# The edge-count stage of a graph network: self loops, mask and in-degrees made by other engines, and x loaded during the stage

### What does this kernel compute?

```python
def _rgcn_conv(x, src, dst, etype, W, root, b):
    seg = dst * num_rel + etype
    sums = jax.ops.segment_sum(x[src], seg, num_segments=num_nodes * num_rel)
    cnt = jax.ops.segment_sum(jnp.ones((src.shape[0],)), seg, num_segments=num_nodes * num_rel)
    mean = (sums / jnp.maximum(cnt, 1.0)[:, None]).reshape(num_nodes, num_rel, -1)
    return jnp.einsum('nri,rio->no', mean, W) + x @ root + b
...
ei = _add_self_loops(edge_index, n)           # graph attention: every node is its own neighbour too
src, dst = (ei[0], ei[1])
e = jax.nn.leaky_relu(alpha_src[src] + alpha_dst[dst], 0.2)
m = jax.ops.segment_max(e, dst, num_segments=n)
...
x = x + _L0_gnn_ref(_layernorm(x, axis=-1), edge_index, edge_type_8, ...)
```

### What does the change do?

- Self loops: for each block TensorE adds the right 8 columns of the identity by one more product into the block's accumulator (c == 0), so that GpSimd adds nothing.
- Mask: TensorE transposes the all-edge counts themselves (float32, 128x128 each), and ScalarE's eviction makes the mask as Relu(1e35 - 1e35 * count). It is now positive, and the later user subtracts it.
- GpSimd has only the constants to make; the low part of the root weights is made on VectorE in one instruction after batch 10, and ScalarE makes the high part from the raw weights in one step instead of two.
- In-degrees: 8 products a block over ten blocks instead of 80 products at once; VectorE takes them a batch later. The transposes stand at blocks 7, 10 and 13 of a round instead of 7, 9 and 11.
- The ring of one-hot tiles has twelve groups instead of six.
- x is loaded on SyncE's queue during the stage, ahead of the records of batch 4, and the layer norm behind loads nothing. The stage for inputs that this path does not fit (`loops_phase`, not run here) gets the same load and the same sign of the mask.

```diff
@@ -286,13 +286,13 @@
 def adjacency_phase(nc, edge_dram, starts, flag, ident, ident_h, c_dram, ctot_dram, no_edge_dram, inv_dram, root, ready,
-                    most_dram):
+                    most_dram, rows, x):
     with Phase(nc, "adj") as ph:
-        GROUPS, HOT, BATCH = 3, 6, 8
+        GROUPS, HOT, BATCH = 3, 12, 8
         PER, SETS = P // SMALL, 3
         ROWS = R + 1
         HALF = NT // 2
...
         relation = ph.sb("relation", [P, R, R], F16)
         stage = ph.sb("stage", [P, 2, NT, R, P], F16)
         stage_all = ph.sb("stage_all", [P, 2, NT, P])
-        none = ph.sb("none", [P, 2, NT, P], F16)
+        mask = ph.sb("mask", [P, 1])
         none_turned = ph.sb("none_turned", [P, 2, NP])
         least = ph.sb("least", [R, NP])
         inverse = ph.sb("inverse", [R, NP])
         acc = ph.ps("acc", [P, SETS, 2, 512])
         degree = ph.ps("degree", [R, P])
         turned = ph.ps("turned", [P, 512])
-        ids_made, batch_made, hot_made, products, staged, looped, none_made = (ph.sem(x) for x in (
-            "ids_made", "batch_made", "hot_made", "products", "staged", "looped", "none_made"))
+        ids_made, batch_made, hot_made, products, staged = (ph.sem(x) for x in (
+            "ids_made", "batch_made", "hot_made", "products", "staged"))
         degrees, degrees_taken, inverted, turned_s, turned_out, inv_out = (ph.sem(x) for x in (
             "degrees", "degrees_taken", "inverted", "turned", "turned_out", "inv_out"))
         rec_in = [ph.sem(f"rec_in{k}") for k in range(2)]
         stored, all_out, none_out = ([ph.sem(f"{x}{k}") for k in range(2)] for x in ("stored", "all_out", "none_out"))
+        x_in, cleared = ph.sem("x_in"), ph.sem("cleared")
         w_hi, w_lo, w_raw, powers = ready
         most, most_row = ph.sb("most", [P, 1]), ph.sb("most_row", [P, P])
         top, scale = ph.sb("top", [P, 1]), ph.sb("scale", [P, 1])
-        root_in, most_made, most_out, most_in, scaling, w_scaled, w_hi_made = (ph.sem(x) for x in (
-            "root_in", "most_made", "most_out", "most_in", "scaling", "w_scaled", "w_hi_made"))
+        root_in, most_made, most_out, most_in, scaling, w_hi_made = (ph.sem(x) for x in (
+            "root_in", "most_made", "most_out", "most_in", "scaling", "w_hi_made"))
         rounds = SMALL_BLOCKS // PER
         THIRDS = [(0, 4), (4, 4), (8, 2)]
 
...
                 def run():
                     for b in range(SMALL_BLOCKS):
                         k = b // BATCH
+                        if b == 4 * BATCH:
+                            sp.dma_start(rows[:, 0:NT - 1, :], x[0:(NT - 1) * P, :].rearrange("(t p) d -> p t d", p=P))\
+                                .then_inc(x_in, 16)
+                            sp.wait_ge(cleared, 1)
+                            sp.dma_start(rows[0:LAST, NT - 1, :], x[(NT - 1) * P:N, :]).then_inc(x_in, 16)
                         if k >= 2:
 
                             sp.wait_ge(batch_made, k - 1)
...
                         sp.dma_start(rec[:, b % (2 * BATCH), :, :].rearrange("p a b -> p (a b)"),
                                      edge_dram[bass.ds(start * 4, SMALL_GROUP * 4)].rearrange("(p n) -> p n", p=P))\
                             .then_inc(rec_in[k % 2], 16)
+                    sp.wait_ge(x_in, 32)
                 where_flag(sp, flag, run, False)
 
             @block.gpsimd
...
                     pool.memset(base[:, :, 0:1], 0.0).then_inc(ids_made, 1)
                     for r in range(R):
                         pool.memset(relation[:, r, r:r + 1], 1.0).then_inc(ids_made, 1)
-                    for q in range(rounds):
-                        k = q % 2
-                        pool.wait_ge(staged, (q + 1) * PER)
-                        if q >= 2:
-
-                            pool.wait_ge(turned_s, (q - 1) * len(THIRDS))
-                        pool.tensor_tensor(stage_all[:, k, q, :], stage_all[:, k, q, :], ident[:, :], ALU.add)\
-                            .then_inc(looped, 1)
-                        pool.wait_ge(looped, q + 1)
-                        pool.tensor_scalar(none[:, k, :, :], stage_all[:, k, :, :], 0.0, None, ALU.is_equal)\
-                            .then_inc(none_made, 1)
-                        if q == 4:
-                            for i in range(KB):
-                                pool.wait_ge(w_hi_made, i + 1)
-                                pool.tensor_tensor(w_lo[0][:, i, :], w_raw[:, i, :], w_hi[0][:, i, :], ALU.subtract)
+                    pool.memset(mask[:, :], NO_EDGE).then_inc(ids_made, 1)
+                    pool.memset(rows[:, NT - 1, :], 0.0).then_inc(cleared, 1)
                 where_flag(pool, flag, run, False)
 
             @block.vector
             def _(v):
                 def run():
-                    v.wait_ge(ids_made, 4 + R)
+                    v.wait_ge(ids_made, 5 + R)
 
                     def invert(q):
                         at = slice(q * P, (q + 1) * P)
...
                             v.tensor_scalar(hot_key[:, n % HOT, :], ids[:, :], mine[:, 1:2], None, ALU.is_equal)
                             v.tensor_scalar(hot_all[:, n % HOT, :], ids[:, 0:NT * SMALL], mine[:, 2:3], None,
                                             ALU.is_equal).then_inc(hot_made, 1)
-                        if k % 2 == 0 and k >= 2:
+                        if k % 2 == 1 and k >= 3:
                             invert(k // 2 - 1)
                         if k == 4:
                             v.wait_ge(root_in, 16)
...
                             v.tensor_reduce(top[:, :], most_row[:, :], AXX, ALU.max).then_inc(scaling, 1)
                             v.wait_ge(scaling, 1)
                             power_below(v, scaling, 1, top[:, :], powers[:, 0:1], scale[:, :])
+                        if k == 10:
+                            v.wait_ge(w_hi_made, KB)
+                            v.scalar_tensor_tensor(out=w_lo[0][:, :, :], in0=w_raw[:, :, :], scalar=scale[:, 0:1],
+                                                   in1=w_hi[0][:, :, :], op0=ALU.mult, op1=ALU.subtract)
                     invert(rounds - 1)
                 where_flag(v, flag, run, False)
 
             @block.tensor
             def _(pe):
                 def run():
-                    pe.wait_ge(ids_made, 4 + R)
-
-                    def sum_degrees(q):
-
-                        if q:
+                    pe.wait_ge(ids_made, 5 + R)
+
+                    def sum_degrees(q, m):
+
+                        if q and m == 0:
                             pe.wait_ge(degrees_taken, q)
-                        for m in range(NT):
-                            for r in range(R):
-                                last = pe.matmul(degree[:, :], relation[:, r, :], stage[:, q % 2, m, r, :],
-                                                 start=m == 0 and r == 0, stop=m == NT - 1 and r == R - 1)
-                        last.then_inc(degrees, 1)
-
-                    def turn_none(q, third):
+                        for r in range(R):
+                            last = pe.matmul(degree[:, :], relation[:, r, :], stage[:, q % 2, m, r, :],
+                                             start=m == 0 and r == 0, stop=m == NT - 1 and r == R - 1)
+                        if m == NT - 1:
+                            last.then_inc(degrees, 1)
+
+                    def turn_all(q, third):
                         m0, n = THIRDS[third]
-                        pe.wait_ge(none_made, q + 1)
                         if q or third:
                             pe.wait_ge(turned_out, q * len(THIRDS) + third)
                         for m in range(n):
-                            last = pe.matmul(turned[:, m * P:(m + 1) * P], none[:, q % 2, m0 + m, :], ident_h[:, :],
-                                             start=m == 0, stop=True, skip_group_check=True)
+                            last = pe.transpose(turned[:, m * P:(m + 1) * P], stage_all[:, q % 2, m0 + m, :], ident[:, :])
                         last.then_inc(turned_s, 1)
 
                     def after(q, i):
 
                         if i == 2:
                             pe.wait_ge(staged, (q + 1) * PER)
-                            sum_degrees(q)
-                        if i in (7, 9, 11):
-                            turn_none(q, (i - 7) // 2)
+                        if 2 <= i < 2 + NT:
+                            sum_degrees(q, i - 2)
+                        if i in (7, 10, 13):
+                            turn_all(q, (i - 7) // 3)
                     for b in range(SMALL_BLOCKS):
                         if b >= SETS:
                             pe.wait_ge(staged, b - SETS + 1)
...
                             pe.matmul(to[:, 0, 0:w], hot, hot_key[:, n % HOT, 0:w], start=c == 0, stop=c == GROUPS - 1)
                             pe.matmul(to[:, 1, 0:w], hot, hot_key[:, n % HOT, w:2 * w], start=c == 0, stop=False,
                                       skip_group_check=True)
+                            if c == 0:
+
```

(46 more changed lines are left out.)

### What does the profiler show before the change?

The page is one execution under the profiler, slowest core; times in us unless marked ns, Lnnn a source line. Parts: engine busy times, 40 slices in busy tenths (PEclk is TensorE's granted clock), DMA queues, the critical chain, the costliest instruction groups (busy, mean ns, idle before and its releaser), DMA issues. The chain is left out here.

```text
span 4880.9 us, 69990 instructions
## 1 busy us (share of the span) xinstructions
PE 4124.4 (85%) x26655; PEld 2721.5 (56%) x26655; DVE 2428.9 (50%) x4908; ACT 1165.7 (24%) x2333; POOL 308.7 (6%) x276
## 2 busy tenths in 40 slices
PE   3775799999998699999999797789369838879998
PEld 1443455555554355555555686348335426767777
DVE  8996533333333433333333545467732663357774
ACT  5443111111111111111111221114211311127773
POOL 0111000000000000000000000000200030012220
PEclk9887899999999799999999899899689958989999
DMA  2445111121110211111110101426322222323322
GB/s 58 108 101 136 45 52 52 52 52 52 52 52 31 69 52 52 53 52 53 52 53 19 62 30 59 136 92 183 100 93 66 88 87 89 112 65 79 76 45 87
DMA packets 323625, 347.38 MB, mean 71 GB/s; under 512 B 176883, under 2 KB 265915, under 8 KB 323182
## 3 DMA queue, kind: packets, MB, share of 16 engines
q1 hardware_dynamic: 187598, 251.53, 18.1%
q10 hardware_dynamic: 125584, 41.09, 3.6%
q0 software_dynamic: 10128, 50.35, 3.1%
HBM read 265.39 MB, written 77.37 MB: 70 GB/s over the span
## 5 line engine op out<-in xcount | busy, mean ns | idle before, releaser
L999 PE MATMUL rgcn_sums<-rgcn_counts,x_part 128*128 128x512 f16 (+1 forms) x5760 | 1022.3, 339 | 5.6 <-issue 5.6
L999 PEld LDWEIGHTS rgcn_sums<-rgcn_counts,x_part 128*128 128x128 f16 x5760 | 560.8, 98 | 458.9 <-issue 7.9
L971 PE MATMUL rgcn_prod<-w_hi,rgcn_m_hi 128*128 128x384 f16 x2160 | 705.2, 326 | 18.0 <-DVE rows L1074 18.0
L971 PE MATMUL rgcn_prod<-w_lo,rgcn_m_hi 128*128 128x384 f16 x2160 | 705.0, 326 | 0.0
L971 PE MATMUL rgcn_prod<-w_hi,rgcn_m_lo 128*128 128x384 f16 x2160 | 704.8, 326 | 0.0
L1029 ACT ACTIVATE rgcn_m_hi<-rgcn_mean 128x512 f16<-128x512 f32 (+1 forms) x324 | 173.0, 551 | 1724.6 <-DVE rgcn_mean L1063 1632.7
L1074 DVE SCALAR_TENSOR_TENSOR rows<-rgcn_prod,rgcn_unscale,rows 128x384 f32<-128x384 f32 x360 | 221.7, 616 | 566.4 <-PE rgcn_prod L971 566.2
L1063 DVE TENSOR_TENSOR rgcn_mean<-rgcn_sums,rgcn_inv 128x512 f32<-128x512 f32 (+1 forms) x288 | 161.0, 587 | 671.3 <-PE rgcn_sums L999 660.7
L971 PEld LDWEIGHTS rgcn_prod<-w_hi,rgcn_m_hi 128*128 128x128 f16 x2160 | 211.6, 98 | 160.3 <-DVE rows L1074 20.2
L971 PEld LDWEIGHTS rgcn_prod<-w_hi,rgcn_m_lo 128*128 128x128 f16 x2160 | 211.5, 98 | 140.1 <-issue 0.7
L971 PEld LDWEIGHTS rgcn_prod<-w_lo,rgcn_m_hi 128*128 128x128 f16 x2160 | 211.6, 98 | 139.9 <-issue 0.3
(11 more groups left out here) (425 smaller groups left out, 7136.1 us busy)
## 6 DMA issues: line engine op xcount, KB each, us to landing
rgcn_counts<-edge_counts SPq DMA_DIRECT2D x320, 128.0 KB, 2.1
w_raw<-L_gnn_W POOLq DMA_DIRECT2D x16, 2304.0 KB, 9.4
edge_counts<-adj_stage ACTq DMA_DIRECT2D x80, 320.0 KB, 3.6
agg_counts<-all_counts SPq DMA_DIRECT2D x80, 320.0 KB, 3.0
proj_none<-no_edge SPq DMA_DIRECT2D x20, 640.0 KB, 5.3
experts_raw<-L_ffn_W SPq DMA_DIRECT2D x8, 1152.0 KB, 6.2
rgcn_counts<-edge_counts SPq DMA_DIRECT2D x160, 56.5 KB, 1.8
rgcn_inv<-inverse_degrees POOLq DMA_DIRECT2D x32, 256.0 KB, 3.5
```

What stands on the lines that cost most here:

```text
L971: last = pe.matmul(prod[h][:, 0:HD], a[k][:, f, at], b[w_k][:, f, half(h)], start=f == 0 and b is w_hi and a is m_hi, stop=f == KB - 1 and ...
L999: last = pe.matmul(sums[f][:, 0:width(c)], part[:, s, f * P:(f + 1) * P], counts[:, s % CS, 0:width(c)], start=s == 0 and part is x_hi, st ...
```

### How long did it take before?

| | |
|---|---|
| device time, median of 3 runs | 4882.72 us (4881.97 to 4884.26) |
| the profiled execution | 4882.51 us |
| its span in the profile | 4880.9 us |
| TensorE busy | 4124.4 us (85%), 26655 matmuls |
| VectorE busy | 2428.9 us (50%) |
| ScalarE busy | 1165.7 us (24%) |
| GpSimd busy | 308.7 us (6%) |
| mean granted TensorE clock | 0.925 of full speed |

### Faster or slower?

New time over old: 0.987, so faster.

The changed kernel took 4818.68 us (median of 4 runs, 4817.87 to 4821.18), against 4882.49 us before (4881.97 to 4884.26): 63.8 us less, ratio 0.987 (95% interval 0.9852 to 0.9887).

A forecast was written before the change was run, and what follows sets the result against it. The prediction took VectorE to set the pace of the count stage, stretched by GpSimd and by waits for TensorE. Its terms, 34 + 23 + 5 - 5 - 3 = 54 us, gave 4829 us, range 4812 to 4848.

The forecast's parts named there:

- GpSimd's term: Count stage: GpSimd's mask passes and six subtractions hold VectorE up; 40 us exposed, taken as 34 us of gain.
- The deduction for overlap: Count stage: part of the 40 us exposed behind GpSimd was held to fall into other waits, leaving 34.
- The wait for TensorE: Count stage: the burst of 80 in-degree products fills the ring of six; 23 of 25.1 us of waiting removed.
- New work on VectorE: w_lo made in one VectorE pass over 4608 columns; a cost of 5 us.
- The norm: Layer norm: x is there already, so the 4.9 us of waiting for it and the start go; 5 us gained.
- Record loads and stores: Record loads queued behind the 3.5 MB of x, and denser stores; a cost of 3 us.
- The end of the stage: End of the count stage: the tail of stores was to stay.
- The other side: Count stage: TensorE stays at the lower clock, about 390 us instead of 382; kernel about 4890 us; unlikely, slower 0.02.

### Why was the prediction right, and which term was off?

The prediction was 4829 us, 54 us faster, with a range of 4812 to 4848; the kernel took 4818.7 us, 63.8 us faster. Both mechanisms that it named, GpSimd holding VectorE up and the burst filling the ring, were at work. The 9.8 us that it missed are spread over its terms: 3 us in GpSimd's, 2.1 in the waits for TensorE, 1.3 in the norm and 3 in a cost that never came, less 1.6 by which the end of the stage grew, and 2 that stay open.

**The main cause** is that GpSimd no longer works in the count stage. VectorE, which makes one group of one-hot tiles every 0.61 us, set that stage's pace, and each GpSimd instruction stopped it: an 80-column comparison, 0.23 us by itself, took 3.42 us beside GpSimd's pass and ended 0.03 us after it. With the ten comparison passes alone put back (their result unused) the changed kernel took 4845.3 us, 26.6 more, and the layer norm started 25.7 us later, while the comparisons never waited for TensorE.

**GpSimd's term was 34 us and measured 37; that is the step that was mis-sized.** It counted 3.3 us a pass and then took 6 us off for overlap with other waits. Both were wrong, in opposite directions, so it is in part luck that the term came so near. Nine passes cost 25.9 us, 2.9 each, as the run with the passes back shows. The six subtractions cost 8.7 us by the timeline of the kernel before: the three groups from 257.40 to 267.93 took 10.5 us instead of 1.8 (start us, duration us, engine, instruction; first the subtractions, then VectorE).

```profile
257.71 9.81 POOL L374 TENSOR_TENSOR w_lo<-w_raw,w_hi 128x768 f16<-128x768 f32 x6
```

```profile
253.03 0.25 DVE L401 TENSOR_SCALAR adj_hot_source<-adj_ids,adj_own 128x128 f16<-128x128 f16 x1
...
253.88 0.24 DVE L401 TENSOR_SCALAR adj_hot_source<-adj_ids,adj_own 128x128 f16<-128x128 f16 x1
...
257.40 0.57 DVE L402 TENSOR_SCALAR adj_hot_key<-adj_ids,adj_own 128x640 f16<-128x640 f16 x1
...
261.03 1.80 DVE L402 TENSOR_SCALAR adj_hot_key<-adj_ids,adj_own 128x640 f16<-128x640 f16 x1
...
267.93 0.37 DVE L402 TENSOR_SCALAR adj_hot_key<-adj_ids,adj_own 128x640 f16<-128x640 f16 x1
```

The nine loop additions cost 0.24 us each (the group from 253.03 to 253.88 took 0.85 us instead of 0.61), 2.2 us: 37 in all. No run put the subtractions or the additions back, so these two are read from the timeline alone. The count stage ended 59.2 us earlier; less the 25.1 us of waits for TensorE and plus 5.0 us of new VectorE work that leaves 39.1 us, 2 more than the three parts. The deduction for overlap had no row behind it, and the runs show none: with the passes, the burst and the ring of six all back the norm started 45.6 us later, where the passes alone cost 25.7 and burst and ring 19.1, 44.8 together.

**The Trainium skill** ("SBUF — State Buffer", "Who interferes with whom") says that VectorE's `tensor_scalar` can run in a mode that uses both of its port pairs, that one of them is GpSimd's too, and that then the instruction that comes second blocks fully until the first is done. The trace agrees in the full stop: 3.42 us for 0.23 us of work. Beside GpSimd's six subtractions, 1.67 us each, VectorE's comparisons took 1.6 to 1.8 us each, whatever their size (80, 128 or 640 columns).

**The wait for TensorE: 23 us forecast of the 25.1 us in the profile; all 25.1 went.** The prediction gave this gain to eight products a block and twelve slots together. Each alone is enough: with a ring of six and spread products VectorE did not wait (4821.3 us), nor with twelve slots and a burst of 80 (4820.2 us). With both undone the kernel took 4838.3 us, and VectorE waited 18.7 us, nine times 2.1. A burst takes 4.6 us, seven to eight groups of 0.61 us, more than six slots and less than twelve. The prediction put all of the 25.1 us down to burst and ring; 6.4 us of it have something else behind them. In the kernel before, VectorE stopped after four groups in each of the nine bursts, and with burst and ring alone put back after five in eight of nine: TensorE met the burst one group further behind, 5.5 us in nine rounds, and in eight of the nine at the lower clock. What made it so is open. With GpSimd's passes put back as well the wait was 19.0 us and the time 4864.6 us, so the passes do not do it wherever they stand; but there 5.1 us passed between a pass and the burst behind it in one round, in the kernel before 3.9 us in that round, and whether that comes from the inverse of the in-degrees, which the change moved, or from the loop addition was not tried.

**New work on VectorE: 5 us forecast, 5.0 measured** for the low part of the weights, priced from a reduction over the same 4608 columns.

**The norm: 5 us forecast.** From its start to the first instruction of the convolution it took 28.2 us instead of 34.5, 6.3 less: the 4.9 us of waiting for x, and the clearing of the last rows, 0.7 us, that VectorE no longer makes there, are most of it. With x loaded in the norm again the statistics waited 4.4 us for it and the convolution began 5.8 us later.

**Record loads and stores: 3 us of cost forecast, none came.** VectorE waited for edge records only at the first batch, 12.6 us as before (12.4), though DMA moved 196 GB/s from 100 to 150 us instead of 103. With x taken out of the stage again, the stage ended where it did (norm at 416.8 us against 417.0).

**The end of the stage was to stay as long as it was**: from the start of the last comparison to the norm it grew from 29.5 to 31.1 us.

**The other side** was that TensorE would stay at its lower clock and set the pace, at about 4890 us. It did not: the granted clock in the stage rose (0.96 instead of 0.90 from 300 to 350 us), and with the passes put back it was between 0.86 and 0.91 from 100 to 400 us. Behind the idle time beside a pass the 320-column products took 0.47 us, at the 1.2 GHz level, and 0.30 us at the 2.4 GHz level. The passes are not all that lets it fall: after the change it was 0.91 from 150 to 200 us, with no GpSimd work, behind 4.2 us in which TensorE stood idle beside a reduction on VectorE.

The sum of what the runs and traces show: 37.0 for GpSimd, 25.1 for the waits and 6.3 for the norm, less 5.0 for the new VectorE pass and 1.6 for the tail, is 62 us, of 63.9 us at the start of the convolution; the other 2 us are not accounted for.

### What carries over to other kernels?

Where VectorE sets the pace with `tensor_scalar` comparisons, a GpSimd instruction on SBUF beside it is not free work on an idle engine: count its duration almost in full against VectorE (2.9 of 3.6 us a pass here), and give such work to TensorE or to an eviction that happens anyway. A burst on the engine behind a ring costs only what the ring does not hold: compare burst length over group pace (4.6 us / 0.61 us) with the slots, less one or two for what the engine is behind (VectorE got only five or four groups into a burst with six slots, and waited 2.1 us where six full slots would have left 1.0), and either deepen the ring or spread the burst; here doing both brought no more than one. When a stop falls on the engine that sets the pace, deduct nothing for overlap unless a row shows a wait that it could fall into.

### What did the hardware show beyond what was expected?

A GpSimd pass did not cost its whole length: VectorE still finished a 640-column comparison in 0.37 us that began as GpSimd's record did (300.27 against 300.24), and only the next one stood still, so that 2.9 us of some 3.6 us were lost. And the stop travels: TensorE, without work for 3.4 us in the kernel before and for 4.8 us with only the passes put back, came out at the lower clock and made a group in 0.60 us, just VectorE's pace of 0.61, so that it could not work off its backlog until the clock rose again.
